# A graph layer with routed experts: first loads, row buffers and order of routing in the gate stage, and where expert weights are split

## The diff under test

Ahead of the gate stage: the first block's x, the gate's weights and its bias are loaded at the end of the edge stage's SyncE program, into places of their own. The gate stage starts with the loads of blocks 1 and 2. It has four row buffers. On ScalarE a tile's ReLU of the next block now comes ahead of the copy of this block, with ReLUs in excess of this block's tiles behind the deviations; the exponentials of the block before come at tile 2 (before: half of the block), `choose` at tile 2 (before: a third), `count` at tile 3 (before: half plus one), `give_slots` at tile 5 (before: the block's tiles less two).

In the expert stage the raw w1 and w2 have a buffer each, and the split parts two places each, by the expert's parity. The next expert's w1 is loaded behind this expert's block 1 and split in block 2; its w2 is loaded behind block 2 and split in block 3. Before, w1 was split at the end of block 3 and w2 in block 0 of its own expert. At the start both matrices are loaded ahead of the first slots.

```diff
 # edges, SyncE, behind its last chunk loads
+            first = z.turn * P
+            sp.dma_start(T["gate_x_first"][:], x[0:first, :].rearrange("(t p) n -> p t n", p=P)).then_inc(gate_loaded, 16)
+            sp.dma_start(T["gate_w"][:], ...).then_inc(gate_loaded, 16)
+            sp.dma_start(T["gate_b"][:], ...).then_inc(gate_loaded, 16)
             sp.wait_ge(zeroed, 16 * ZC)
+            sp.wait_ge(gate_loaded, 48)
 # route
-    TR, XR, RR = 3, 4, 3
+    TR, XR, RR = 3, 4, 4
-            load(0)
-            sp.dma_start(gw[:], ...)
-            sp.dma_start(gb[:], ...)
             load(1)
+            load(2)
             for b in range(NB):
                 store(b)
-                if b + 2 < NB:
+                if 2 < b + 2 < NB:
                     load(b + 2)
 # route, ScalarE
-                for u in range(max(k, more)):
-                    if u < k:
-                        copy(firsts[b] + u)
+                for u in range(k):
                     if u < more:
                         relu(b + 1, u)
-                    if u == k // 2 and b > 0:
+                    copy(firsts[b] + u)
+                    if u == 2 and b > 0:
                         exps(b - 1)
                 deviations(b)
+                for u in range(k, more):
+                    relu(b + 1, u)
 # route, VectorE
-                    if b > 0 and u == k // 3:
+                    if b > 0 and u == 2:
                         choose(b - 1)
-                    if b > 0 and u == k - 2:
+                    if b > 0 and u == 5:
                         give_slots(b - 1)
 # route, TensorE
-                    if b > 0 and u == sizes[b] // 2 + 1:
+                    if b > 0 and u == 3:
                         count(b - 1)
 # experts
-        w_raw = sb("w_raw", [P, K1 * z.hidden])
-        w1_high, w1_low = ...
-        w2_high, w2_low = ...
+        w1s, w2s = sb("w1_raw", [P, K1, z.hidden]), sb("w2_raw", [P, K2, z.dim])
+        w1_highs, w1_lows = ([sb(f"w1_{n}{i}", [P, K1, z.hidden]) for i in range(2)] for n in ("high", "low"))
+        w2_highs, w2_lows = ([sb(f"w2_{n}{i}", [P, K2, z.dim]) for i in range(2)] for n in ("high", "low"))
 # experts, SyncE, in load_x
-                if b == 1:
-                    load_w2(m, i)
-            all_blocks(sp, load_x, load_w)
+                if b == 1 and not (last_pair(m) and i == 1):
+                    load_w1(*next_expert(m, i))
+                if b == 2 and not (last_pair(m) and i == 1):
+                    load_w2(*next_expert(m, i))
+            load_w1(0, 0, True)
+            load_w2(0, 0, True)
+            all_blocks(sp, load_x)
 # experts, VectorE, between the subtractions of h
-                    if b == 0 and f == 1:
-                        split_w2(m, i, first and i == 0)
+                    if b == 0 and f == 1 and first and i == 0:
+                        split_w2(0, 0, True)
+                    if b == 2 and f == 1 and not (last_pair(m) and i == 1):
+                        split_w1(*next_expert(m, i))
+                    if b == 3 and f == 1 and not (last_pair(m) and i == 1):
+                        split_w2(*next_expert(m, i))
                     if f == 3 and not last:
                         normalise(*following(m, i, b), False)
...
                 if not last:
                     split_x(*following(m, i, b), False)
-                    if b == NB - 1:
-                        split_w1(*following(m, i, b)[0:2], False)
```

More of the change, by code:

```diff
@@ L536, in in_threes, with edges @@
         group(numbered(max(a, b), end))
-def edges(nc, z, edge_attr, T, D, acc):
+def edges(nc, z, edge_attr, x, gate_w, gate_b, T, D, acc):
     C, G, W, DC = z.chunks, CHUNK_STEPS, z.row, z.dot_chunks
@@ L593, in edges @@
         zeros_set, zeroed, acc_zeroed = sem("zeros_set"), sem("zeroed"), sem("acc_zeroed")
+        gate_loaded = sem("gate_loaded")
         zeros = sb("zeros", [P, 2, z.slot_row])
@@ L686, in _ @@
             in_threes(sp, DC, C, without_edges)
+            first = z.turn * P
+            sp.dma_start(T["gate_x_first"][:], x[0:first, :].rearrange("(t p) n -> p t n", p=P)).then_inc(gate_loaded, 16)
+            sp.dma_start(T["gate_w"][:], gate_w.rearrange("(k p) e -> p k e", p=P)).then_inc(gate_loaded, 16)
+            sp.dma_start(T["gate_b"][:], gate_b.rearrange("(a b e) -> a b e", a=1, b=1).to_broadcast([P, 2 * z.turn, z.experts]))\
+              .then_inc(gate_loaded, 16)
             sp.wait_ge(zeroed, 16 * ZC)
+            sp.wait_ge(gate_loaded, 48)
         @block.vector
@@ L1047, in route @@
         xb = [sb(f"gate_x{i}", [P, 2 * U, z.dim]) for i in range(2)]
+        x_of = lambda b: T["gate_x_first"] if b == 0 else xb[b % 2]
         rows = [sb(f"slot_row{i}", [P, 2 * U, R]) for i in range(RR)]
@@ L1052, in route @@
         std = sb("gate_std", [P, 2 * U])
-        gw, gb = sb("gate_weights", [P, K, E]), sb("gate_bias", [P, 2 * U, E])
+        gw, gb = T["gate_w"], T["gate_b"]
         gwc = sb("gate_centred", [P, K, E])
@@ L1067, in route @@
         psC, psG = ps("route_ps"), ps("gate_mean_ps")
-        w_loaded, w_summed, w_centred, inv_ready = map(sem, ("gate_w_loaded", "gate_w_summed", "gate_w_centred", "inv_ready"))
+        w_summed, w_centred, inv_ready = map(sem, ("gate_w_summed", "gate_w_centred", "inv_ready"))
         x_loaded = [sem(f"gate_x_loaded{i}") for i in range(2)]
+        x_loads = lambda b: 16 * (len(range(2 - b % 2, b + 1, 2)) + (b == last))
         sent = [sem(f"rows_sent{i}") for i in range(RR)]
@@ L1087, in load @@
                 full = sizes[b] - (b == last)
-                if b >= 2:
+                if b >= 3:
                     sp.wait_ge(x1_ready, end(b - 2))
@@ L1104, in store @@
                       .then_inc(stored[b % RR], 16)
-            load(0)
-            sp.dma_start(gw[:], gate_w.rearrange("(k p) e -> p k e", p=P)).then_inc(w_loaded, 16)
-            sp.dma_start(gb[:], gate_b.rearrange("(a b e) -> a b e", a=1, b=1).to_broadcast([P, 2 * U, E])).then_inc(w_loaded, 16)
             load(1)
+            load(2)
             for b in range(NB):
                 store(b)
-                if b + 2 < NB:
+                if 2 < b + 2 < NB:
                     load(b + 2)
@@ L1173, in add @@
             def add(b, u):
-                if u == 0:
-                    v.wait_ge(x_loaded[b % 2], 16 * uses(b, 2) + 16 * (b == last))
+                if u == 0 and b > 0:
+                    v.wait_ge(x_loaded[b % 2], x_loads(b))
                 v.wait_ge(relu_ready, firsts[b] + u + 1)
                 row = rows[b % RR][:, u, 0:z.dim]
-                nc.vector.tensor_tensor(row, row, xb[b % 2][:, u, :], ALU.add).then_inc(x1_ready, 1)
+                nc.vector.tensor_tensor(row, row, x_of(b)[:, u, :], ALU.add).then_inc(x1_ready, 1)
             def statistics(b, u):
@@ L1291, in count @@
                 nc.tensor.matmul(at, T["ones"][:], view(cum_all)[:, :, 0:k], start=False, stop=True).then_inc(counted, 1)
-            pe.wait_ge(w_loaded, 32)
             for k in range(K):
@@ L1349, in experts @@
         assert K1 * z.hidden == K2 * z.dim and NB == 4 and z.dim == M * P
-        w_raw = sb("w_raw", [P, K1 * z.hidden])
-        w1s, w2s = (w_raw[:].rearrange("p (k n) -> p k n", k=k) for k in (K1, K2))
-        w1_high, w1_low = sb("w1_high", [P, K1, z.hidden]), sb("w1_low", [P, K1, z.hidden])
-        w2_high, w2_low = sb("w2_high", [P, K2, z.dim]), sb("w2_low", [P, K2, z.dim])
+        w1s, w2s = sb("w1_raw", [P, K1, z.hidden]), sb("w2_raw", [P, K2, z.dim])
+        w1_highs, w1_lows = ([sb(f"w1_{n}{i}", [P, K1, z.hidden]) for i in range(2)] for n in ("high", "low"))
+        w2_highs, w2_lows = ([sb(f"w2_{n}{i}", [P, K2, z.dim]) for i in range(2)] for n in ("high", "low"))
         b1s = [sb(f"b1s{i}", [P, K2]) for i in range(2)]
@@ L1385, in following, with next_expert, last_pair, all_blocks @@
             return (m, i, b + 1) if b + 1 < NB else (m, 1, 0) if i == 0 else (m + 1, 0, 0)
-        def all_blocks(engine, one, before=None):
+        def next_expert(m, i):
+            return (m, 1) if i == 0 else (m + 1, 0)
+        def last_pair(m):
+            return isinstance(m, int) and m == turns - 1
+        def all_blocks(engine, one):
             def turn(m, first=False, last=False):
                 for i in range(2):
-                    if before:
-                        before(m, i, first)
                     for b in range(NB):
@@ L1407, in _, with load_w1 @@
             b2_v = b2.rearrange("e (k p) -> (e k) p", p=P)
-            def load_w(m, i, first):
+            def load_w1(m, i, first=False):
                 e = 2 * m + i
                 if not first:
-                    sp.wait_ge(yT_ready, (2 * m + i - 1) * NB * M)
-                if not (first and i == 0):
-                    sp.wait_ge(w2_split, e)
+                    sp.wait_ge(w1_split, e)
+                    sp.wait_ge(yT_ready, (e - 1) * NB * M)
                     sp.sem_inc(z.passed, 1)
```

(42 more changed lines are left out.)

## What the kernel has to compute

```python
# x (12500, 256); 200000 edges sorted by dst; edge_attr (200000, 128)
def gnn(x, src, dst, edge_attr):                     # x is layer-normalised here
    h = x @ Wn.T + bn;  e = edge_attr @ We.T + be
    a = leaky_relu(sum((h[src] + e) * attn, -1), 0.01)
    a = softmax of a over the edges of one dst
    return relu(segment_sum(h[src] * a, dst))
def ffn(h):                                          # h is layer-normalised here
    probs = softmax(h @ gate_w + gate_b)             # 8 experts
    idx, prb = argmax, max of probs
    pos = running count of nodes that chose the same expert
    buf[idx, pos] = h  where pos < C                 # C = 1954
    y = relu(buf @ w1 + b1) @ w2 + b2                # 256 -> 1024 -> 256, per expert
    return nan_to_num(y[idx, pos] * prb, 0 where not kept)
x = x + gnn(layernorm(x), ...)
out = x + ffn(layernorm(x))
```

## Baseline

| what | value |
|---|---|
| time, median of 3 | 3395.47 us (3394.56 to 3400.73) |
| profiled execution: own time, span | 3392.97 us, 3391.2 us |
| TensorE busy, share of the span | 2555.5 us, 75% |
| VectorE busy | 2092.4 us, 62% |
| ScalarE busy | 1904.2 us, 56% |
| GpSimd busy | 1865.6 us, 55% |
| gate stage, first to last own instruction | about 2301 to 2551 us |
| mean granted TensorE clock, 2350 to 2550 us | 0.50 of full speed |
| the same, 2600 to 2800 us | 1.00 |

### Profiler output for the unedited kernel

How to read it: one execution, slowest core, us unless ns; L and a number is a source line. 1 busy time by engine, 2 the same in 40 slices (tenths; PEclk the granted TensorE clock), 3 DMA queues, 4 the chain that set the end, 5 groups by cost and what they waited for, 6 DMA issues and landing times. The chain is left out here.

```text
span 3391.2 us, 56543 instructions
## 1 busy us (share of the span) xinstructions
PE 2555.5 (75%) x9027; PEld 1715.9 (51%) x9027; DVE 2092.4 (62%) x9574; ACT 1904.2 (56%) x4921; POOL 1865.6 (55%) x1944
## 2 busy tenths in 40 slices
PE   6836777777777777777776777765556999999998
PEld 5723343434434444344433343435555777877776
DVE  6556666666666666666666666654533665666664
ACT  3546565655656656565565656655433555555554
POOL 4067777777777777777777777760551112111121
PEclk9957777676777776776677767875557999999999
DMA  6666666665666666665555655433532212112110
GB/s 189 184 186 170 169 173 172 174 173 169 169 173 180 170 169 171 168 181 157 157 156 160 163 160 156 109 94 121 194 116 74 62 45 63 56 55 70 62 43 14
DMA packets 423706, 460.17 MB, mean 136 GB/s; under 512 B 71719, under 2 KB 353754, under 8 KB 423447
## 3 DMA queue, kind: packets, MB, share of 16 engines
q0 software_dynamic: 91344, 243.87, 26.1%
q1 hardware_dynamic: 305123, 187.58, 18.9%
q10 hardware_dynamic: 26980, 26.23, 2.5%
HBM read 389.00 MB, written 77.70 MB: 138 GB/s over the span
## 5 line engine op out<-in xcount | busy, mean ns | idle before, releaser
L613 POOL DMA_INDIRECT gathered<-node_rows,chunk_src x1664 | 1590.4, 956 | 607.2 <-issue 462.7
L1004 PE MATMUL sums<-gathered,onehot 128*128 128x257 f32 x3328 | 1422.8, 555 | 470.5 <-DVE node_sums L855 202.1
L1004 PEld LDWEIGHTS sums<-gathered,onehot 128*128 128x128 f32 x3328 | 762.6, 263 | 947.0 <-issue 401.6
L934 ACT ACTIVATE onehot<-dist,prob,neg_prob 128x128 f32<-128x128 f32 x1664 | 806.0, 484 | 505.8 <-PE sums L1004 499.1
L855 DVE TENSOR_TENSOR node_sums<-sums,node_sums 128x257 f32 x1560 | 648.5, 416 | 67.8 <-DVE node_sums L855 35.8
L923 ACT ACTIVATE dist<-iota,neg_pos 128x128 f32<-128x128 f32 x1664 | 643.6, 387 | 8.2 <-issue 8.1
L1667 POOL DMA_INDIRECT out<-slot_out,slot_rows x128 | 140.6, 1098 | 697.0 <-DVE slot_out L1627 665.3
L703 DVE CUSTOM_DVE_ANT_0 edge_rows<-edge_rows,we_attn 128x128 f32<-128x128 f32 x1568 | 433.3, 282 | 6.2 <-DMA edge_rows<-in_edge_attr 6.1
L1573 DVE TENSOR_TENSOR h_low<-h_raw,h_high 128x512 fp32r<-128x512 f32 x256 | 175.6, 690 | 299.4 <-ACT h_high L1540 299.4
L852 DVE SCALAR_TENSOR_TENSOR node_sums<-node_sums,factor,sums 128x257 f32 x104 | 50.2, 482 | 416.9 <-PE sums L1004 228.1
L1537 ACT ACTIVATE h_raw<-exp_psH,b1s 128x512 f32<-128x512 f32 x256 | 178.5, 697 | 148.0 <-PE exp_psH L1472 135.3
(11 more groups left out here) (218 smaller groups left out, 3054.1 us busy)
## 6 DMA issues: line engine op xcount, KB each, us to landing
edge_rows<-in_edge_attr SPq DMA_DIRECT2D x195, 512.0 KB
gathered<-node_rows,chunk_src POOLq DMA_INDIRECT x1664
expert_rows<-zeros SPq DMA_DIRECT2D x64, 260.0 KB
slot_rows<-expert_rows SPq DMA_DIRECT2D x32, 520.0 KB, 3.7
w_raw<-in_L_ffn_w SPq DMA_DIRECT2D x16, 1024.0 KB, 5.9
node_rows<-node_row ACTq DMA_DIRECT2D x13, 903.0 KB, 7.2
node_x<-in_x ACTq DMA_DIRECT2D x13, 896.0 KB, 6.5
gate_x<-in_x SPq DMA_DIRECT2D x6, 1792.0 KB, 15.4
```

The lines of the kernel that those rows point to most:

```text
L613: pool.indirect_dma_start(rows[i][:, g, 0:W], None, D["table"][:, :], bass.IndirectOffsetOnAxis(idx[i][:, g:g + 1], 0)).then_inc(gathered[ ...
L934: nc.scalar.activation(onehot[:, g % RING, :], dist[:, g % RING, :], ACT.Relu, scale=neg_prob[i][:, g:g + 1], bias=prob[i][:, g:g + 1]).th ...
L1004: nc.tensor.matmul(sums[g % RING][:, 0:S], onehot[:, g % RING, :], rows[i][:, g, 0:S], start=True, stop=True).then_inc(step_summed, 1)
```

## Measured

New time over old: 0.9703, so faster.

The change made the kernel faster: 3296.22 us (3295.62 to 3296.99) against 3396.98 us (3394.56 to 3400.73) before, a ratio of 0.9703, 95% interval 0.9686 to 0.9719. That is 100.8 us less; 87 us had been forecast.

A forecast was written before the change was run, and what follows sets the result against it. Sends (some 18 us) and VectorE (14 plus 4 to 5 us) were to pace gate blocks near 21 us. Gate 23.8 - 5 + 65 - 8, about 76 us; experts 13 less 2; total about 87 us less: 3309 us, range 3288 to 3334.

The forecast's parts named there:

- The wait for the sends would vanish, with some 8 of 65 us returning: Gate stage: ScalarE's 65.4 us wait behind sends vanishes with four buffers and early routing; 8 us return as transfer or routing waits.
- a period near 21 us: Gate stage, steady state: a block would take near 21 us instead of about 32.
- 18 us of sends and 18 to 19 us of VectorE a block: Gate stage, per block: 14 sends of 1.0 us with gaps, some 18 us; VectorE about 14 us tiles, 4 to 5 routing.
- The bias load in the edge stage would cost nothing there: Gate stage start: bias and first x load in the edge stage on a free SyncE queue, so TensorE's 23.8 us wait goes.
- the next block's x, given 5 us: Gate stage start: the second block's x must still land, two large loads starting together; about 5 us given back.
- A second place for the split weights would bring 13 us less 2 us at the start: Expert hand-overs: splits move into blocks where VectorE idles, saving 13 of TensorE's 17.7 us wait; 2 us lost at first expert.
- 2 us at the start: First expert: x queues behind the second weights, 2 us lost.
- The rival, transfers in contention that keep a block at 32 us: Gate blocks stay 32 us; splits delay TensorE 3.4 us in two blocks per expert: about 3415 us; chance of slower 0.02.

## Afterwards

### Why the forecast's direction was right and its size 14 us short

**Main cause.** Most of the 100.8 us come from the gate stage, where ScalarE's first ReLU of a block no longer waits for GpSimd's sends out of the same row buffer: 65.4 us before, none after. With three buffers and the old order of routing put back together, and the rest of the change kept, that wait was 65.5 us and the kernel took 3358.62 us, 62.4 us more. The fourth buffer does nearly all of it: with three buffers and the new order the kernel took 44.3 us more, with four and the old order only 2.4 us more. With three buffers the new order shortens the wait, from 65.5 to 48.5 us: slots come sooner, and GpSimd's pauses ahead of the middle blocks shrink from some 13.5 to some 10.6 us. With the fourth buffer the sends are a block older anyway. The second place for each split weight matrix is worth 24.4 us (the old expert stage behind the new gate stage), the early loads 13.1 us (loads put back at the start of the gate stage). 62.4, 24.4 and 13.1 make 99.9 us: put back one at a time, the parts add up to the whole, within the scatter of these runs (up to 8.4 us from the lowest to the highest of one kernel).

**The wait for the sends would vanish, with some 8 of 65 us returning: right mechanism, slightly too cautious.** Forecast 57 us, measured 62.4. The forecast saw a period near 21 us; it was 19.1 us. The 21 us do not follow from its own terms, 18 us of sends and 18 to 19 us of VectorE a block. VectorE was not the limit: it was busy 38.6 of 50 us. GpSimd's sends have that pace, fourteen at 1.0 us with pauses of 0.3 us and one IOTA; the forecast's 18 us for them was close. It left out TensorE, the fullest engine, busy 47.74 of 50 us at a granted clock of 0.50, and the tiles came at the same 19.1 us a block. Which of the two sets the end was tried: with half of the gate's product left out, the tiles came at 15.7 us a block until they waited for sends, and 37.2 us of TensorE's busy time in these matmuls were gone (48.4 us instead of 85.6), but the kernel was only 7.2 us faster, about what the sends' earlier start gives (the second block's first send came 35.6 us into the stage instead of 42.0).

**The bias load in the edge stage would cost nothing there: this step failed.** The gate stage lost its 23.8 us, and the next block's x, given 5 us, cost 0.3 us. But the 56 KB broadcast holds up the gathers of the edge stage: for about 15 us the core moves 3 to 36 GB/s, and the first x and the gate's weights, loaded just ahead of it, have landed by its start. VectorE waits 22.1 us for one chunk of rows, and the edge stage ends some 7 us later (2309.0 us on average over six kernels with the early loads, 2301.9 over two without). Forecast 18.8 us net, measured 13.1. That the SyncE queue was free said nothing of the transfers that shared the engines with it. The Trainium skill, "DMA: Bandwidth & Descriptors", section "Specifications", gives 512 B as the least transfer for line rate. The trace agrees as far as it goes: this load repeats a run of eight fp32 values, 32 bytes, and landed in 21.8 us where 896 KB landed in 5.3. Whether short runs or the repeated address slow it was not tried, nor was the bias load moved alone.

**A second place for the split weights would bring 13 us less 2 us at the start: the largest miss in size.** Measured 24.4 us, 22.5 us between the expert stages of the two profiled executions. The forecast counted only part of the 17.7 us for which TensorE waited on the split; all of it went, for the two splits find room in blocks 2 and 3 among VectorE's waits (it idled 299 us ahead of its 256 subtractions before the change, 282 us after). The start cost 0.9 us (15.8 to 16.7 us from the issue of the first weights' DMA load to the first product), not 2. And the first layer's matmuls became 5.5 us shorter, 617.9 to 612.4 us over 1536, which a forecast by waits alone leaves out. 17.7, less 0.9, and 5.5 make 22.3 of the 22.5 us. The granted clock was 1.00 in the 200 us stretches from 2600 to 3200 us where it had been 0.97 to 1.00. Before the change some falls stand beside a hand-over, where TensorE pauses: the 20 us from 2860 us, with TensorE busy 17.33 us, had 0.91, those from 2840 and from 2880 us, with 20.00 us, had 1.00. But with the old expert stage put back only 2.5 of the 5.5 us returned, so what gave the other 3 us stays open.

**The rival, transfers in contention that keep a block at 32 us, did not come.** The core moved 266 GB/s at 0.80 of the DMA engines' time in the gate stage, and the blocks still took 19.1 us. The splits, now in front of subtractions, did not delay TensorE either: in the expert stage of the changed kernel no wait of its matmuls is put down to a split or to a subtraction of h.

### What to carry to other kernels

When a ring of buffers is drained by a slow engine, count how old the drain is when the next user needs the buffer: one more buffer can be worth more than any reordering, and once it is there the reordering is nearly free and nearly worthless. After that, look which engine then runs without a pause; here it was the sender, with TensorE at the same pace beside it, and work taken off TensorE bought only an earlier start. A load that is hidden behind another stage is free only if its transfer leaves that stage's transfers alone, so price it by what the DMA engines move meanwhile.

### What the runs showed of the hardware

- A 56 KB broadcast of 32 bytes took 20.7 to 22.7 us to land in the eight kernels, and for about 15 us of that nearly every other transfer of the core stood still: 3 to 36 GB/s in the changed kernel, where 66 to 155 GB/s flowed in the same 40 us without it. In the kernel before, which issued it in the gate stage with the next block's x right behind it, the core moved 2 to 3 GB/s from 2306 to 2319 us.
- In the changed kernel TensorE ran at half clock (granted 0.50, the 1.2 GHz level) from 2320 us to the end of the gate stage, though it was busy 47.74 us of the 50 from 2350 us by the records, with 128x8 products and 128x128 transposes. In the expert stage it started 128x512 matmuls at 2503 us, after 2.1 us of idle time; they took 0.63 us each until 2508.8 us and 0.39 us from 2509.1 us on.
- An indirect send of 128 rows occupied GpSimd for 0.97 to 1.19 us (median 0.97) with 0.30 us between two: the 98 of them and their issue gaps are 126.8 us, 72% of the gate stage after.
